# Norm blocks shared between VectorE and ScalarE, the transformer's set-up spread over the engines, and the last norm moved into the last block

## The edit

The add blocks put the scaling on ScalarE and let VectorE add groups of four tiles and take the statistics of the sums for the next layer's norm, which then skips its own pass. In the linear attention VectorE takes the statistics of the output while ScalarE copies it out of PSUM. The transformer's first block loads weights and tables by SyncE, splits and scales on ScalarE and VectorE, clears only strips, and issues the first two shifts. The last turn of GpSimd's loop over layers is written out apart, without the loading of a next layer. The last norm runs at the end of the second block, in two halves, on VectorE and ScalarE.

```diff
@@ normalise_rows @@
-    stats = m.sb("stats", [P, N_TILES, 6])
+    stats = m.sb("stats", [P, N_TILES, 6]) if taken is None else taken
...
+            if taken is None:
+                for n in range(N_TILES):
+                    if arrived is not None:
+                        v.wait_ge(arrived[n // 8], 2 * DMA)
+                    nc.vector.bn_stats(stats[:, n, :], x[:, n, :]).then_inc(stat, 1)
+                v.wait_ge(stat, N_TILES)
+            counted = N_TILES if taken is None else 0
...
-def add_normalised(nc, ctx, tag, x, y):
+def add_normalised(nc, ctx, tag, x, y, x_stats, taken=None):
...
+            nc.vector.scalar_tensor_tensor(shift[:], mv[:, :, 0], -1.0, rstd[:], ALU.mult, ALU.mult).then_inc(shift_ready, 1)
+            for g in range(GROUPS):
+                sl = slice(G4 * g, G4 * g + G4)
+                v.wait_ge(scaled, G4 * (g + 1))
+                nc.vector.tensor_tensor(x[:, sl, :], x[:, sl, :], y[:, sl, :], ALU.add).then_inc(summed, 1)
+                if g:
+                    v.wait_ge(summed, g)
+                    for n in range(G4 * g - G4, G4 * g):
+                        nc.vector.bn_stats(x_stats[:, n, :], x[:, n, :]).then_inc(next_stat, 1)
+            v.wait_ge(summed, GROUPS)
+            for n in range(N_TILES - G4, N_TILES):
+                nc.vector.bn_stats(x_stats[:, n, :], x[:, n, :]).then_inc(next_stat, 1)
+
+        @block.scalar
+        def _(act):
+            act.wait_ge(shift_ready, 1)
             for n in range(N_TILES):
-                nc.vector.tensor_scalar(y[:, n, :], y[:, n, :], mv[:, n, 0:1], rstd[:, n:n + 1], ALU.subtract, ALU.mult
-                                        ).then_inc(scaled, 1)
-            for g in range(GROUPS):
-                if g % 2:
-                    continue
-                v.wait_ge(scaled, G4 * (g + 2))
-                sl = slice(G4 * g, G4 * (g + 2))
-                nc.vector.tensor_tensor(x[:, sl, :], x[:, sl, :], y[:, sl, :], ALU.add).then_inc(summed, 1)
+                nc.scalar.activation(y[:, n, :], y[:, n, :], ACT.Identity, scale=rstd[:, n:n + 1], bias=shift[:, n:n + 1]
+                                     ).then_inc(scaled, 1)
...
@@ linear_attention @@
-            normalise_rows(nc, c2, "cn", x, xn, lambda g: xT[:, G4 * g:G4 * g + G4, :], ident)
+            normalise_rows(nc, c2, "cn", x, xn, lambda g: xT[:, G4 * g:G4 * g + G4, :], ident, taken=x_stats)
...
+            @block.vector
+            def _(v):
+                for g in range(GROUPS):
+                    v.wait_ge(y_out, g + 1)
+                    for n in range(G4 * g, G4 * g + G4):
+                        nc.vector.bn_stats(y_stats[:, n, :], y[:, n, :]).then_inc(y_stat, 1)
...
-            add_normalised(nc, c2, "ca", x, y)
+            add_normalised(nc, c2, "ca", x, y, x_stats, taken=y_stats)
...
@@ windowed_transformer: first block @@
+            stage = (wstage, sq[:, 0, :], sq[:, 1, :])
...
+                for c in range(3):
+                    sp.dma_start(stage[c], w["Wqkv"][0:1, :, c * 1024:(c + 1) * 1024].rearrange("l p n -> p (l n)")
+                                 ).then_inc(weight_in[c], DMA)
+                sp.dma_start(tabs[:, :, 0:J * HD], w["rotary"].rearrange("p a j d -> p a (j d)")).then_inc(tables_in, DMA)
+                for a, name in enumerate(("q_scale", "k_scale")):
+                    sp.dma_start(qks[:, a, :], w[name][0:1, :].broadcast_to([P, HD])).then_inc(tables_in, DMA)
                 sp.dma_start(maskf, w["mask"].rearrange("p v h k -> p v (h k)")).then_inc(loaded, DMA)
                 sp.dma_start(ident[:], w["ident"]).then_inc(loaded, DMA)
                 sp.dma_start(decay[:], w["decay"]).then_inc(loaded, DMA)
+                for g in range(2):
+                    sp.wait_ge(vector_rows, G4 * (g + 1))
+                    if g:
+                        sp.wait_ge(shift_main, DMA * g)
+                        sp.wait_ge(shift_row, DMA * g)
+                    sp.dma_start(xs[1:P, g * 2:g * 2 + 2, :, D // 2:D], xb[0:P - 1, g * 2:g * 2 + 2, :, :]).then_inc(shift_main, DMA)
+                    sp.dma_start(xs[0:1, g * 2 + 1:g * 2 + 3, :, D // 2:D], xb[P - 1:P, g * 2:g * 2 + 2, :, :]
+                                 ).then_inc(shift_row, DMA)
...
+                pool.dma_start(wo[:], w["Wo"][0:1].rearrange("l (c p) n -> p (l c) n", p=P)).then_inc(wo_dma, DMA)
                 for b in range(B):
-                    for jj in range(2):
-                        nc.gpsimd.memset(kT[b][jj][:], 0.0).then_inc(init, 1)
+                    nc.gpsimd.memset(kT[b][0][:, :, 0:WINDOW], 0.0).then_inc(init, 1)
                 nc.gpsimd.memset(qx[:].rearrange("p c s t -> p (c s t)"), 0.0).then_inc(init, 1)
-                nc.gpsimd.memset(pr[:].rearrange("p g n t -> p (g n t)"), 0.0).then_inc(init, 1)
+                for g in (1, 3):
+                    nc.gpsimd.memset(pr[:, g, :, 0:WINDOW], 0.0).then_inc(init, 1)
                 nc.gpsimd.memset(tabs[:, :, J * HD:(J + 1) * HD], 0.0).then_inc(init, 1)
-                prepare_attention(pool, 0, 0)
+
+            @block.scalar
+            def _(act):
+                for c in range(3):
+                    act.wait_ge(weight_in[c], DMA)
+                    nc.scalar.activation(wh[:, c * 1024:(c + 1) * 1024], stage[c], ACT.Copy).then_inc(w_hi, 1)
+                act.wait_ge(scaling, 1)
+                for n in range(N_TILES):
+                    nc.scalar.activation(xs[:, n // B, n % B, 0:64], x_outer[:, n, 0:64], ACT.Identity, scale=rstd[:, n:n + 1],
+                                         bias=shift0[:, n:n + 1]).then_inc(scalar_rows, 1)
+                for n in range(BY_VECTOR, N_TILES):
+                    nc.scalar.activation(xb[:, n // B, n % B, :], x_outer[:, n, 64:D], ACT.Identity, scale=rstd[:, n:n + 1],
+                                         bias=shift0[:, n:n + 1]).then_inc(scalar_rows, 1)
+                act.wait_ge(loaded, 3 * DMA)
+                nc.scalar.activation(mask[:], maskf, ACT.Copy).then_inc(cast, 1)
+                nc.scalar.activation(identb[:], ident[:], ACT.Copy).then_inc(cast, 1)
             @block.vector
             def _(v):
-                nc.vector.memset(xs[:].rearrange("p j b d -> p (j b d)"), 0.0).then_inc(zeroed, 1)
                 nc.vector.memset(magic[:], RSQRT_MAGIC + 1).then_inc(zeroed, 1)
+                nc.vector.memset(xs[0:1, 0, :, D // 2:D], 0.0).then_inc(zeroed, 1)
                 nc.vector.memset(ssq[:, :, :, 1], 1e-24).then_inc(floor_set, 1)
                 nc.vector.memset(guess_offset[:], float(RSQRT_MAGIC)).then_inc(floor_set, 1)
-                for b in range(B):
-                    nc.vector.memset(vals[b][:], 0.0).then_inc(init, 1)
-
-                nc.vector.memset(act2[64:P, :, :], 1.0).then_inc(init, 1)
-                nc.vector.memset(magic32[:], RSQRT_MAGIC + 1).then_inc(zeroed, 1)
                 for n in range(N_TILES):
-                    nc.vector.bn_stats(stats[:, n, :], x_outer[:, n, :]).then_inc(stat, 1)
+                    nc.vector.bn_aggr(mv[:, n, :], x_stats[:, n, :]).then_inc(stat, 1)
                 v.wait_ge(stat, N_TILES)
-                for n in range(N_TILES):
-                    nc.vector.bn_aggr(mv[:, n, :], stats[:, n, :]).then_inc(stat, 1)
-                v.wait_ge(stat, 2 * N_TILES)
...
+                nc.vector.scalar_tensor_tensor(shift0[:], mv[:, :, 0], -1.0, rstd[:], ALU.mult, ALU.mult).then_inc(scaling, 1)
+                for n in range(BY_VECTOR):
+                    nc.vector.tensor_scalar(xb[:, n // B, n % B, :], x_outer[:, n, 64:D], mv[:, n, 0:1], rstd[:, n:n + 1],
+                                            ALU.subtract, ALU.mult).then_inc(vector_rows, 1)
+                for c in range(3):
+                    sl = slice(c * 1024, (c + 1) * 1024)
+                    v.wait_ge(w_hi, c + 1)
+                    nc.vector.tensor_tensor(wl[:, sl], stage[c], wh[:, sl].bitcast(F32), ALU.subtract).then_inc(w_lo, 1)
+                v.wait_ge(tables_in, 3 * DMA)
+                for a in range(4):
+                    t3 = tabs[:, a, 0:J * HD].rearrange("p (j d) -> p j d", d=HD)
+                    nc.vector.tensor_tensor(t3, t3, qks[:, a // 2, :].unsqueeze(1).broadcast_to([P, J, HD]), ALU.mult
+                                            ).then_inc(tab_ready, 1)
...
@@ second block: SyncE @@
-                for g in range(GROUPS):
-                    if g:
-                        sp.wait_ge(shift_main, DMA * g)
-                        sp.wait_ge(shift_row, DMA * g)
+                for g in range(2, GROUPS):
+                    sp.wait_ge(shift_main, DMA * g)
+                    sp.wait_ge(shift_row, DMA * g)
...
+                xo = x_outer[:].rearrange("p (j b) d -> p j b d", b=B)
+                for q in range(4):
+                    js = slice(q * J // 4, (q + 1) * J // 4)
+                    for b in range(B):
+                        sp.wait_ge(summed, 4 * q + 2 * b + 2)
```

(101 more changed lines are left out.)

114 lines of the change are left out of this document (31 added, 83 removed).

## The program it belongs to

```python
def _layernorm(x, axis=-1, eps=1e-05):
    m = jnp.mean(x, axis=axis, keepdims=True)
    v = jnp.var(x, axis=axis, keepdims=True)
    return (x - m) / jnp.sqrt(v + eps)
# windowed transformer: six times
#   x = shift_tokens(x) -> attn_layer (window 32, 16 heads of 64, l2 norm, rotary) -> add
#   x = shift_tokens(x) -> ffn_layer (layer norm, a * gelu(gate)) -> add
# shift_tokens: the upper 64 of the 128 columns come from the row before
```

## The kernel as it stood

| | us |
|---|---|
| median of 3 runs | 5351.41 (5348.85 to 5356.74) |
| the profiled execution | 5351.48 |
| its span in the trace | 5349.4 |
| TensorE busy (matmul) | 4834.7, 90% |
| VectorE busy | 4001.6, 75% |
| ScalarE busy | 3801.5, 71% |
| GpSimd busy | 2451.8, 46% |

### Its profile

How to read it: one execution, slowest core, us unless ns; L and a number is a source line. 1 busy time by engine, 2 the same in 40 slices (tenths; PEclk the granted TensorE clock), 3 DMA queues, 4 the chain that set the end, 5 groups by cost and what they waited for, 6 DMA issues and landing times. The chain is left out here.

```text
span 5349.4 us, 143894 instructions
## 1 busy us (share of the span) xinstructions
PE 4834.7 (90%) x42260; PEld 4056.9 (76%) x42260; DVE 4001.6 (75%) x11113; ACT 3801.5 (71%) x12345; POOL 2451.8 (46%) x3763
## 2 busy tenths in 40 slices
PE   7989689981699988999899998999979999899994
PEld 5669678971588877888678886888868888688873
DVE  6666767777588877888678886788868887688875
ACT  3334234430599977999689995899959999599982
POOL 0000000002466645666366663666636666366660
PEclk9979789995899999999999998999989999899997
DMA  1002000001111111111111111111111111111111
GB/s 38 2 1 59 20 1 0 0 0 40 25 27 28 28 48 30 27 28 28 46 30 28 28 28 49 28 28 28 25 52 27 28 26 32 46 28 28 26 51 28
DMA packets 106552, 149.24 MB, mean 28 GB/s; under 512 B 65341, under 2 KB 76882, under 8 KB 105554
## 3 DMA queue, kind: packets, MB, share of 16 engines
q1 hardware_dynamic: 96578, 107.27, 8.7%
q0 software_dynamic: 9232, 33.12, 2.0%
HBM read 49.13 MB, written 2.10 MB: 10 GB/s over the span
## 5 line engine op out<-in xcount | busy, mean ns | idle before, releaser
L2095 ACT ACTIVATE d_probs<-d_S_ps,d_neg_max 128x96 f32<-128x96 f32 x3072 | 1000.4, 342 | 13.4 <-DVE d_neg_max L2309 3.8
L1698 POOL TENSOR_TENSOR d_qk<-d_qk,d_sin_terms 128x512 f32<-128x512 f32 x768 | 961.1, 1272 | 29.7 <-DVE d_sin_terms L2281 29.7
L1873 PEld LDWEIGHTS d_S_ps<-d_kT,d_q_blocks 128*128 128x128 f32 x6144 | 790.4, 192 | 2.2
L1873 PE MATMUL d_S_ps<-d_kT,d_q_blocks 128*128 128x96 f32 x6144 | 789.8, 272 | 0.0
L2281 DVE TENSOR_TENSOR d_qk<-d_A_ps,d_tables 128x512 f32<-128x512 f32 x768 | 527.6, 687 | 223.2 <-ACT d_squares L2051 157.6
L2095 ACT ACTIVATION_READ_ACCUMULATOR d_probs<-d_S_ps,d_neg_max 128x1 f32 x3072 | 640.1, 208 | 0.0
L1830 PE MATMUL d_A_ps<-d_wqkv_hi,d_xT_hi 128*128 128x512 f32 x1152 | 557.9, 484 | 20.3 <-DVE d_sin_terms L2281 15.6
L2051 ACT ACTIVATE d_squares<-d_A_ps 128x512 f32<-128x512 f32 x768 | 462.7, 602 | 125.3 <-PE d_A_ps L1832 125.0
L2281 DVE TENSOR_TENSOR d_sin_terms<-d_A_ps,d_tables 128x512 f32<-128x512 f32 x768 | 522.8, 681 | 0.0
L2103 ACT ACTIVATE d_probsT<-d_PT_ps 96x512 f32<-96x512 f32 (+1 forms) x768 | 460.1, 599 | 78.6 <-PE d_PT_ps L1883 78.5
L1837 PE MATMUL d_T_ps<-d_ident,d_qk 128*128 128x128 f32 x3072 | 482.5, 280 | 34.1 <-POOL d_qk L1735 30.2
(11 more groups left out here) (407 smaller groups left out, 10753.5 us busy)
## 6 DMA issues: line engine op xcount, KB each, us to landing
d_v_early<-d_v SPq DMA_DIRECT2D x192, 256.0 KB, 3.0
d_v_early<-d_v SPq DMA_DIRECT2D x192, 128.0 KB, 2.3
d_tables<-L_ffn_rotary POOLq DMA_DIRECT2D x7, 2048.0 KB, 8.3
d_qk<-L_ffn_Wqkv POOLq DMA_DIRECT2D x21, 512.0 KB, 3.9
d_xs<-d_xb SPq DMA_DIRECT2D x56, 127.0 KB
d_xs<-d_xb SPq DMA_DIRECT2D x96, 63.5 KB
ax_fp_blocks<-L_ffn_blocks_gu SPq DMA_DIRECT2D x16, 256.0 KB, 3.6
ax_fp_scales<-L_ffn_scales_gu SPq DMA_DIRECT2D x64, 64.0 KB, 2.9
```

The costliest lines, as they stand in the source:

```text
L1698: nc.gpsimd.tensor_tensor(c4[:, :, s, :], c4[:, :, s, :], s4[:, :, 1 - s, :], ALU.add).then_inc(rotated, 1)
L1873: last = nc.tensor.matmul(S[g % 2][:, n * SEEN:(n + 1) * SEEN], qx[:, p, half, :], kT[b][jj][:, p, HALF * half:HALF * half + SEEN], start= ...
L2095: nc.scalar.activation(pr[:, g, n, seen_columns(g)], S[g % 2][:, n * SEEN:(n + 1) * SEEN], ACT.Exp, bias=nmax[:, g, n:n + 1], accum_out=de ...
```

## Timing with the edit

Change in run time: -1.5%.

The changed kernel takes 5271.62 us (median of 4 runs, 5263.16 to 5285.3) against 5354.07 for the kernel before on the same chip (median of 4, 5348.85 to 5357.8). The ratio is 0.9846, 95% interval 0.9831 to 0.9861: 82.5 us off.

The account below looks back on a forecast made before the run. The prediction took the kernel as serial in the add blocks (VectorE alone works) and at the transformer's ends (TensorE stands still): 14 + 5 + 32 + 32 + 2 = 85 us off, so 5266 us, 8 times in 10 between 5253 and 5284.

Parts of the forecast that it names:

- The end, −32: Kernel's end: VectorE's 26.88 us wait for shifts the last norm doesn't read goes; end near 5317 instead of 5349, 32 us off.
- The add blocks, three times −4.8: Add blocks with next statistics: ScalarE's scaling covers VectorE's additions and statistics; 14.7 instead of 19.5 us, three times, 14 us off.
- The linear attention's statistics under the copies, −5: Linear attention: the 6.3 us of statistics go under the copies, less about 1, so 5 us off.
- The set-up, −32: Transformer's first block: ends near 1297, first tile 34 us earlier; clearings moved into the loop give back 2: 32 us off.
- half of VectorE's scaling: Transformer's first block: VectorE loses half its scaling, ScalarE taking 48 rows at an estimated 0.33 us; part of the 32 us.
- The last layer without GpSimd's loading, −2: Last of the six layers: running without GpSimd's loading of a next layer may give 2 us.
- The other side, 0.6 us lost in each tile of the loop: Layers' loop: GpSimd's separate last layer or later clearings disturb 192 tiles, costing 115 us, giving 5381 us; chance of slower 0.02.

## Review

### Why the prediction was right in its total, and where two steps failed

The measured outcome is 5271.62 us, 82.5 us off; 5266 was forecast, 85 us off. The direction and nearly the size were right, but that the total came so close is partly luck: the third add block was set 6.9 us too high and the set-up 5.3 us too low. The main cause: the time came out of both ends of the transformer. At the end, the last norm no longer waits for a shift that it doesn't read; with only that wait put back, the kernel takes 25.2 us more. At the start, the set-up passes its first shift to SyncE 8.3 us after its first instruction (1276.60 − 1268.26) instead of 51.8 (1322.87 − 1271.11), and TensorE gets its first early values (the values of the neighbouring tile that its window reaches into) 37.3 us earlier. The add blocks give the smaller part.

- **The end, −32.** Right: 30.8 measured. The argument was that the wait of 26.88 us was for data the norm doesn't use; put back, it showed 26.48 us in the trace, and the stretch grew from 34.0 to 59.0 us.
- **The add blocks, three times −4.8.** The rate of ScalarE was right (estimated 0.41 us a tile, measured 0.39), and so were the first two: −4.2 and −4.3. The third failed through double counting. The 4.8 is the gain of a block together with the next norm's 6.3 us of statistics; behind the third block those statistics stood in the transformer's set-up, and their removal was counted there as well. The block by itself should have been forecast 1.5 us longer (6.3 − 4.8); it grew by 2.1, from 19.6 to 21.7 us.
- **The linear attention's statistics under the copies, −5.** Right: −5.3, from 38.35 to 33.0 us.
- **The set-up, −32: its block to end 26 us after its start, and the first tile to come 34 us earlier.** This is the step that failed most in its reasoning. Its size at the first tile was off: the first tile came after 31.8 us, not about 27, and so 29.5 us earlier. A shift was taken as 9.5 us from issue to landing, but the first took 14.9 (1276.60 to 1291.49), as the issue of its one-row transfer alone took 11.81 us: it was sent while the set-up's own loads kept the DMA engines 0.97 busy (1277 to 1281 us). Second, the first tile was the wrong place to read the gain. TensorE's next wait, for the early values, took 35.56 us before; those are sent by the queue that first works off all eight shifts, whatever the tiles do. With one early shift instead of two the first tile came 6 us sooner and TensorE's first product with early values 1.2 us later. With none, the first tile came only 2.6 us later, but the product 10.5. So the gain is set by how much earlier the chain of shifts begins, less its lengthening from 74.6 to 80.8 us: 43.4 − 6.1 = 37.3, as measured. And with the six late shifts shortened from 9.35 to 3.4 us each, the kernel took 5241.19 us, 30 less again, and the wait was gone.
- **What makes the set-up fast.** The prediction gave several causes. GpSimd's weights put back cost 8.6 us at the early values, as the later shifts then wait for a block that ends after 41.9 us; beside GpSimd, VectorE's 16 half rows took 6.56 us instead of 3.65. That ScalarE takes rows, which the sum counted as half of VectorE's scaling, brought nothing that the trace shows: with all rows on VectorE the first tile came after 30.5 us, where two traces of the changed set-up have 30.4 and 31.8. With the early shifts undone alone, 26.8 of the 37.3 us were still there (130.2 − 103.4), and the first shift left 24.8 us after the first instruction instead of 51.8. What the weights, the statistics moved out (6.3 us) and the strips each give of that was not run apart; the two costs of 10.5 and 8.6 us, each undone beside the other, do not make a sum.
- **The last layer without GpSimd's loading, −2.** Not seen: 652.7 us before and 652.6 after. The same layer took 649.1 to 654.6 us in the traces of six variants of the changed kernel, each with one edit outside the layers' loop, so 2 us cannot be resolved either way.
- **The other side, 0.6 us lost in each tile of the loop.** Didn't come: layers two to six together took 3267.4 us before and 3270.2 after, and 3260 to 3266 in the six variants.

The terms by measurement: 8.5 + 3.2 + 37.3 + 30.8 + 0 = 79.8 us, against 14 + 5 + 32 + 32 + 2. The first is the first two add blocks, the second the linear attention with the third block (5.3 − 2.1). The difference from 82.5 is within the scatter of code that the change doesn't touch: the first stage alone took 616.45 us in one trace and 624.27 in the other.

### What to carry to other kernels

Follow a gain to the next wait behind it, and read a queue of DMA issues as an engine with a program of its own: data that were ready 43 us earlier stood behind transfers that nothing near needed. When a term is taken from one stage and used for another, say which rows it contains, or the same 6 us are counted twice. At a kernel's end, look at each wait for whether its data are read at all.

### What the runs showed of the hardware

In the changed kernel's trace the chain of waits has 8.5 us for a shift of 127 rows by four pieces of 256 bytes, 127 KB; with 112 rows to a transfer, 112 KB landed in a median of 2.3 us, and 15 rows in 2.1. From 1341 to 1347 us, where a 127-row shift is all that moves, the DMA share is 0.07, about one of the core's 16 DMA engines, at 16 GB/s; in the middle of a 112-row transfer (1307.1 to 1307.5 us in that run's trace) it is 0.92, at 191 GB/s. The Trainium skill (DMA: Bandwidth & Descriptors, Why a DMA increments its semaphore by 16 and not by 1) says that a transfer is spread over the largest number of engines up to 16 that divides its slowest dimension, and names 127 partitions as a case of one. Times and shares agree with it.

A transfer's issue isn't always short. Behind a shift of 127 rows on SyncE's queue, the issue of the one-row transfer mostly takes about 6.5 us, and behind the shorter shifts 0.67. The first one in the set-up takes 11.81 us; with the weights' loads issued by GpSimd instead of SyncE it took 11.95, so it isn't those loads standing ahead of it in SyncE's queue. In both traces the loads were still moving as the shift was sent: the DMA share was 0.97 from 1277 to 1281 us in the one and 1.05 from 1269 to 1273 us in the other. With no shift in the set-up the first was sent at 1285.64 us, when the loads had landed; the DMA share was then 0.08 and the same issue took 6.47 us. That issue takes 10.3 to 12.0 us in all the traces with an early shift, so its extra 4 to 5.5 us go with the set-up's own loads, which the shift meets on the DMA engines when it is sent early.

Over the 14 us from 64 to 78 us of the first stage, where the two kernels run the same code, the granted clock (TensorE's clock as a share of its full 2.4 GHz) differs. The windows view of before, then of after (columns: window, its length, busy us of TensorE, its weight loads, VectorE, ScalarE and GpSimd with counts, granted clock, DMA share, GB/s):

```profile
64.00:78.00 14.00, 14.00 (x135) 8.89 (x134) 8.58 (x23) 4.17 (x17) 1.32 (x4) 0.99 0.01 2
```

```profile
64.00:78.00 14.00, 14.00 (x85) 8.72 (x84) 4.14 (x13) 2.98 (x12) 0.65 (x2) 0.50 0.00 1
```

At 0.50 (1.2 GHz) TensorE has 85 matmuls done where it had 135. Two of the six variants with one edit each show 0.50 in this window too and reach the first add block at about 624 us; the other four show 0.96 to 1.00 and reach it at 617 to 618. So it comes and goes with the same code; with one trace of before, whether the change makes it likelier stays open.

The clock also shows behind the set-up. In the 107 us from the first tile its mean was 0.77 in after, with TensorE busy 70.7 us, and 0.95 with the six late shifts shortened, where TensorE was busy 93.5 us. Most of the 30 us is the wait all the same. From the first tile to the first early product TensorE took 35.6 us without its wait in after (92.9 − 31.8 − 25.5) and 35.0 with the shortened shifts (65.6 − 30.6), and from there to the first layer's end 618.2 against 615.6. So of the first layer's 28.7 us 25.5 are the wait, and some 3 are left for the clock and the scatter.
